# Loads spread singly over a head loop, its weight transposes at every third item, and one layer's expert transposes issued behind it

**Profile.** The page is one execution under the profiler, slowest core; times in us unless marked ns, Lnnn a source line. Parts: engine busy times, 40 slices in busy tenths (PEclk is TensorE's granted clock), DMA queues, the critical chain, the costliest instruction groups (busy, mean ns, idle before and its releaser), DMA issues.

```text
span 517.5 us, 11526 instructions
## 1 busy us (share of the span) xinstructions
PE 476.7 (92%) x4065; PEld 357.9 (69%) x4065; DVE 379.7 (73%) x980; ACT 394.8 (76%) x768; POOL 296.8 (57%) x244
## 2 busy tenths in 40 slices
PE   7668989999999999988999999989899888999993
PEld 6346767777777777766777777785567664766773
DVE  4857656776776776765766777758977789899987
ACT  4898778998998998977898899934635658777772
POOL 4577556787887887877698798731730001251102
PEclk9699999999999999999999999997989999999998
DMA  7589899999998899999999999970000003334211
GB/s 191 143 135 200 164 218 200 186 193 182 196 192 195 186 201 192 193 186 218 204 193 182 179 196 193 198 190 0 2 1 1 1 2 81 84 90 96 42 22 43
DMA packets 252473, 72.06 MB, mean 139 GB/s; under 512 B 234256, under 2 KB 251008, under 8 KB 252416
## 3 DMA queue, kind: packets, MB, share of 16 engines
q1 hardware_dynamic: 250512, 70.67, 69.4%
q10 hardware_dynamic: 1904, 0.66, 0.5%
HBM read 12.58 MB, written 0.52 MB: 25 GB/s over the span
## 4 chain that ended last, share of the span: by engine, by line
PE 37%; DVE 10%; ACT 4%; issue 3%; DMA 2%; POOL 2%; DVEq 0%; ACTq 0%; POOLq 0%
PE ps L1291 7%; PE ps L1309 3%; PE ps L1311 3%; PE ps L1310 3%; DMA ptT<-phl 2%; PE ps L1562 2%; PE ps L1564 2%; PE ps L1563 2%; PE ps L1547 2%; PE ps L1549 2%; PE ps L1548 2%; PE ps L1509 1%; PE ps L1219 1%; DVE mid L1132 1%; DVE x_cur L1015 1%
## 5 line engine op out<-in xcount | busy, mean ns | idle before, releaser
L415 POOL TENSOR_TENSOR phl<-probs,phl 128x768 f16<-128x768 f32 x128 | 210.2, 1643 | 70.0 <-ACT phl L577 69.5
L869 DVE TENSOR_REDUCE neg_max<-ps 128x1 f32<-128x768 f32 x128 | 121.8, 952 | 42.0 <-PE ps L1291 41.0
L569 ACT ACTIVATE probs<-ps,neg_max 128x768 f32<-128x768 f32 x128 | 115.6, 903 | 7.8 <-DVE neg_max L869 3.0
L577 ACT CAST phl<-probs 128x768 f16<-128x768 f32 x128 | 106.5, 832 | 11.5 <-DMA ptT<-phl 7.6
L1291 PE MATMUL ps<-kv,qkh 128*128 128x512 f16 (+1 forms) x512 | 105.5, 329 | 7.3 <-ACT qkh L563 4.2
L1309 PE MATMUL ps<-ptT,kv 128*128 128x256 f16 x384 | 104.7, 273 | 3.9 <-issue 2.5
L1311 PE MATMUL ps<-ptT,kv 128*128 128x256 f16 x384 | 104.7, 273 | 0.0
L1310 PE MATMUL ps<-ptT,kv 128*128 128x256 f16 x384 | 104.7, 273 | 0.0
L1291 PEld LDWEIGHTS ps<-kv,qkh 128*128 128x128 f16 x512 | 46.8, 98 | 28.7 <-ACT qkh L563 7.3
L1291 PE MATMUL ps<-kv,qkl 128*128 128x512 f16 (+1 forms) x256 | 63.2, 329 | 0.0
L410 POOL TENSOR_TENSOR rstd<-var_e,minus_half 128x4 f32<-128x4 f32 (+2 forms) x14 | 14.4, 1027 | 78.1 <-DVE var_e L799 67.6
(11 more groups left out here) (199 smaller groups left out, 966.6 us busy)
## 6 DMA issues: line engine op xcount, KB each, us to landing
ptT<-phl SPq DMA_TRANSPOSE x128, 3.6
w_in_sb<-in_L_ffn_w_in SPq DMA_DIRECT2D x16, 128.0 KB, 2.9
mid<-in_L_ffn_w_out SPq DMA_DIRECT2D x16, 128.0 KB, 2.8
w1n<-in_L_ffn_w SPq DMA_DIRECT2D x8, 256.0 KB, 3.4
w2n<-in_L_ffn_w SPq DMA_DIRECT2D x8, 256.0 KB, 3.4
w<-in_L_xattn_Wkv SPq DMA_DIRECT2D x1, 896.0 KB, 5.8
ctx_sb<-in_ctx SPq DMA_DIRECT2D x3, 256.0 KB, 6.9
w<-in_L_xattn_Wq SPq DMA_DIRECT2D x1, 448.0 KB, 3.2
```

What stands on the lines that cost most here:

```text
L415: pool.tensor_tensor(lo, probs[:, j, :], hi, ALU.subtract).then_inc(probs_low_ready, 1)
L569: nc.scalar.activation(probs[:, j, :], S_PS[j][:, 0:NK], ACT.Exp, bias=neg_max[:, j:j + 1], accum_out=den[:, 2 * (n % 8) + j, :]).then_inc ...
L577: nc.scalar.copy(phl[:, n % 2, j, 0:NK], probs[:, j, :]).then_inc(probs_high_ready, 1)
L869: nc.vector.tensor_reduce(neg_max[:, j:j + 1], S_PS[j][:, 0:NK], op=ALU.max, axis=AX.X, negate=True).then_inc(max_ready, 1)
```

**Old kernel.**

| what | value |
|---|---|
| time, median of 3 runs | 518.54 us (516.51 to 520.13) |
| profiled execution, its own time | 519.44 us |
| its span in the profile | 517.5 us |
| TensorE busy | 476.7 us (92%) |
| ScalarE busy | 394.8 us (76%) |
| VectorE busy | 379.7 us (73%) |
| GpSimd busy | 296.8 us (57%) |
| probabilities' exponentials, first and last start | 20.2 and 336.3 us |
| probability transposes | 128, each 3.6 us from issue to landing (median) |

**Computes.**

```python
x = x + L0_xattn(ctx, layernorm(x), ...)   # 16 heads of 64; 256 latents per batch, over 512 + 256 keys
x = x + L0_ffn(layernorm(x), ...)          # 8 experts: h = xt @ w_in[e].T; y += gate * (h @ w_out[e].T), no nonlinearity
x = x + L1_xattn(layernorm(x), ctx, ...)   # one head, gated
x = x + L1_ffn(layernorm(x), ...)          # 8 experts: y = gelu(x @ w1[e].T + b1[e]) @ w2[e].T + b2[e]
```

**Patch.** The eleven small loads, until now issued together at item 4, are issued one by one at items 6, 9, ..., 36. The first two experts' weights of layer 1 are loaded in halves at every other item from 21 to 35, in place of whole matrices at items 37 and 38. The parts of layer 0's second expert weights are made at two of every three items from item 33 on, and so one transpose of them is issued in every third item; the parts of layer 1's first two experts are made at eight named items, two of them ahead of the last of the former. The four transposes of these, and the eight loads of the second biases, are issued behind the loop. TensorE's wait for the last exponentials moves behind one item's attention and one projection.

```diff
--- before.py
+++ after.py
@@ -20,7 +20,9 @@
 PAIR_ITEMS = 2 * B
 E, FF = 8, 512
 PART_ITEM = 15
-PART_STEPS = 5 * E
+OUT_PART_ITEM = 33
+OUT_PART_GAP = 3
+EXPERT_PART_ITEMS = (50, 53, 56, 57, 58, 59, 61, 62)
 E_VECTOR = 5
 FT = FF // P
 LN_EPS = 1e-5
@@ -270,8 +272,10 @@
 
             return 6 if p == 1 else PAIR_ITEMS * (p - 1) + 4
 
-        free_items = [n for n in range(PART_ITEM, ITEMS) if n not in {pair_AB_item(p) for p in range(1, NPAIR)}]
-        part_steps = dict(zip(free_items, range(PART_STEPS)))
+        in_part_items = [n for n in range(PART_ITEM, OUT_PART_ITEM) if n not in {pair_AB_item(p) for p in range(1, NPAIR)}]
+        out_part_items = [OUT_PART_ITEM + OUT_PART_GAP * e + i for e in range(E) for i in range(2)]
+        part_steps = dict(zip([*in_part_items, *out_part_items, *EXPERT_PART_ITEMS], range(5 * E)))
+        high_parts = {k: i + 1 for i, k in enumerate(part_steps[n] for n in sorted(part_steps) if part_steps[n] % 2 == 0)}
         pairs_T = {pair_T_item(p): p for p in range(1, NPAIR)}
         pairs_AB = {pair_AB_item(p): p for p in range(1, NPAIR)}
 
@@ -295,16 +299,19 @@
             sp.wait_ge(ctx_loaded[1], 16)
             pair_weights(1, NPAIR, w_rest_loaded)
 
-            def small_loads():
-                for i, name in enumerate(("L0_ffn_w_gate", "L1_ffn_router_w")):
-                    load(sp, small[:, i * D:(i + 1) * D], A[name], small_loaded)
-                load(sp, b1n[:, :], A["L1_ffn_b1"].rearrange("e (t p) -> (e t) p", p=P), small_loaded)
-                for i, name in enumerate(("L1_xattn_norm_w", "L1_xattn_gate_b", "L1_ffn_ln_w", "L1_ffn_ln_b")):
-                    load(sp, rows1[:, i, :], A[name].partition_broadcast(P), rows1_loaded)
-                load(sp, rb_row[:, :], A["L1_ffn_router_b"].partition_broadcast(P), rows1_loaded)
-                load(sp, qk1w[:, 0, :], A["L1_xattn_q_w"], qk1w_loaded)
-                load(sp, qk1w[:, 1, :], A["L1_xattn_k_w"], qk1w_loaded)
-                load(sp, qk1w[:, 2, :], A["L1_xattn_gate_w"], qk1w_loaded)
+            def small_load(i):
+
+                if i < 2:
+                    load(sp, small[:, i * D:(i + 1) * D], A[("L0_ffn_w_gate", "L1_ffn_router_w")[i]], small_loaded)
+                elif i == 2:
+                    load(sp, b1n[:, :], A["L1_ffn_b1"].rearrange("e (t p) -> (e t) p", p=P), small_loaded)
+                elif i < 6:
+                    load(sp, qk1w[:, i - 3, :], A["L1_xattn_" + ("q_w", "k_w", "gate_w")[i - 3]], qk1w_loaded)
+                elif i < 10:
+                    name = ("L1_xattn_norm_w", "L1_xattn_gate_b", "L1_ffn_ln_w", "L1_ffn_ln_b")[i - 6]
+                    load(sp, rows1[:, i - 6, :], A[name].partition_broadcast(P), rows1_loaded)
+                else:
+                    load(sp, rb_row[:, :], A["L1_ffn_router_b"].partition_broadcast(P), rows1_loaded)
 
             def keys_back(b):
 
@@ -331,6 +338,16 @@
             def half_out(e, i):
                 f = slice(i * FF // 2, (i + 1) * FF // 2)
                 load(sp, w_out_sb[:, e, f], A["L0_ffn_w_out"][e][:, f], w_out_loaded[e // 4])
+
+            def expert_half(k):
+
+                e, w, i = k // 4, k // 2 % 2, k % 2
+                if w:
+                    f = slice(i * FF // 2, (i + 1) * FF // 2)
+                    load(sp, w2n[:, e, f], w2_v[:, e, f], w2_loaded[e])
+                else:
+                    t = slice(i * FT // 2, (i + 1) * FT // 2)
+                    load(sp, w1n[:, e, t, :], w1_v[:, e, t, :], w1_loaded[e])
 
             def w_out_T(e):
 
@@ -355,28 +372,24 @@
                 probs_T(n)
                 if n in (1, 3, 5):
                     keys_back((n + 1) // 2)
-                if n == B:
-                    small_loads()
+                if n % 3 == 0 and B < n <= B + 33:
+                    small_load(n // 3 - 2)
                 if B < n <= B + 2 * E:
                     half_in((n - B - 1) // 2, (n - B - 1) % 2)
                 if B + 2 * E < n <= B + 4 * E:
                     half_out((n - B - 2 * E - 1) // 2, (n - B - 2 * E - 1) % 2)
-                e = n - B - 4 * E - 1
-                if e in (0, 1):
-                    load(sp, w1n[:, e, :, :], w1_v[:, e, :, :], w1_loaded[e])
-                    load(sp, w2n[:, e, :], w2_v[:, e, :], w2_loaded[e])
+                if B + 2 * E < n <= B + 4 * E and n % 2:
+                    expert_half((n - B - 2 * E - 1) // 2)
                 k = part_steps.get(n - 1, -1)
                 if 2 * E <= k < 4 * E and k % 2:
                     w_out_T(k // 2 - E)
-                if k >= 4 * E and k % 2:
-                    expert_T(*divmod(k // 2 - 2 * E, 2))
-                if e == 2:
-                    sp.wait_ge(b2d_cleared, 1)
-                    for t in range(NT):
-                        load(sp, b2d[t * E:(t + 1) * E, t, :], A["L1_ffn_b2"], b2_loaded)
-
-            if max(part_steps) == ITEMS - 1:
-                expert_T(1, 1)
+
+            for e in range(2):
+                for w in range(2):
+                    expert_T(e, w)
+            sp.wait_ge(b2d_cleared, 1)
+            for t in range(NT):
+                load(sp, b2d[t * E:(t + 1) * E, t, :], A["L1_ffn_b2"], b2_loaded)
             for e in range(E):
                 if e >= 2:
                     expert_T(e, 0)
@@ -443,10 +456,10 @@
                     (e, w), s = divmod(k // 2 - 2 * E, 2), first_w_parts_ready
                     src = (w1n[:, e, :, :].rearrange("p t d -> p (t d)"), w2n[:, e, :])[w]
                     high, low = wparts[:, e, 2 * w, :], wparts[:, e, 2 * w + 1, :]
-                    pool.wait_ge((w1_loaded, w2_loaded)[w][e], 16)
+                    pool.wait_ge((w1_loaded, w2_loaded)[w][e], 32)
                     pool.wait_ge(w_outT_landed[2 * e + w], 32)
                 if k % 2:
-                    pool.wait_ge(w_part_high_ready, k // 2 + 1)
+                    pool.wait_ge(w_part_high_ready, high_parts[k - 1])
                     pool.tensor_tensor(low, src, high, ALU.subtract).then_inc(s, 1)
                 else:
                     pool.tensor_copy(high, src).then_inc(w_part_high_ready, 1)
@@ -621,7 +634,7 @@
 
                 for w in range(2):
                     src = (w1n[:, e % 2, :, :].rearrange("p t d -> p (t d)"), w2n[:, e % 2, :])[w]
-                    act.wait_ge((w1_loaded, w2_loaded)[w][e % 2], 16 * (e // 2 + 1))
+                    act.wait_ge((w1_loaded, w2_loaded)[w][e % 2], 16 * (e // 2 + 2))
                     act.wait_ge((expert_w1T_landed, expert_w2T_landed)[w][e % 2], 16 * (e // 2))
                     nc.scalar.copy(wparts[:, e % 2, 2 * w, :], src).then_inc(expert_w_high_ready, 1)
 
@@ -1406,13 +1419,13 @@
             for i in range(4):
                 pe.wait_ge(w_outT_landed[i], 32)
             pe.wait_ge(w_in_parts_ready, E)
-            pe.wait_ge(probs_ready, 2 * ITEMS)
             for n in range(ITEMS - 3, ITEMS):
                 for half in range(2):
                     attend(n, half)
                 e = 2 * (n - ITEMS + 3)
                 if n == ITEMS - 3:
                     project(n - 1)
+                    pe.wait_ge(probs_ready, 2 * ITEMS)
                 w_in_out(e)
                 if n == ITEMS - 1:
                     norm_T(4, 0, bank(0))
```

**Predicted.** TensorE was taken to set the head loop's pace (busy 39.85 of 40.00 us). Idle gaps of 1.67 + 0.65 + 2.02 + 0.78 + 1.44 = 6.6 us at most, taken as about 5.7, gave 512.8 us, 8 in 10 between 509.5 and 517.5.

**Effect.** The kernel now needs 1.5% less time.

| | before | after |
|---|---|---|
| median | 519.34 us of 4 runs | 511.52 us of 4 runs (510.50 to 512.56) |
| ratio | | 0.9847, 95% interval 0.9812 to 0.9882 |
| profiled execution's span | 517.5 us | 509.1 us |
| TensorE busy | 476.7 us | 471.6 us |

The kernel became 1.5% faster, about 7.9 us by the ratio. First the page of the kernel after: the engines' busy time (share of the span, instructions), and the group of ScalarE that writes the high parts of the probabilities (busy us, mean ns of one; idle time just before them).

A forecast was written before the change was run, and what follows sets the result against it.

The forecast's parts named there:

- The first term: Head loop, 68.94 and 73.10 us: TensorE idles of 1.67 and 0.65 us, put down to eleven small loads in one item, go.
- The last term: Loop's end: TensorE's 1.44 us wait for the last exponential goes, since the moved wait lets it attend first.
- The second term: Head loop, 230.27 and 237.42 us: idles of 2.02 and 0.78 us, put down to eight second-bias loads, go.
- The deduction of 0.9 us: Items 21 to 36: added loads on nearly full DMA queues may cost a fraction of a microsecond; 5.7 of 6.6 us taken.
- the strongest case against the change: Items 21 to 36: added loads push transposes behind TensorE; three stalls cost 8.4 us, time about 520.5 us.
- The 6.6 us that the prediction called the most the change could bring: Head loop and its end: 1.67 + 0.65 + 2.02 + 0.78 + 1.44 us of TensorE idle time removed, giving 512.0 us.
- the four expert transposes behind the loop should be free: Behind the head loop: the four moved transposes cost nothing, as the expert stages come much later.

**Why the prediction was right, and where one of its steps was not.**

The prediction was 512.8 us, faster; measured were 511.5 us when it was first run and 510.7 us when it was repeated, from 519 us before.

The main cause of the gain is that TensorE no longer stands still in the head loop for probability transposes that were late behind bursts of loads. TensorE sets the pace there, so each gap counted in full: 5.7 us of gaps left the loop, and it became 5.9 us shorter, 310.2 in place of 316.1 us from the first to the last exponential. The way runs over ScalarE, which waited 7.6 us for such transposes in the kernel before and not at all after. The moved wait for the last exponentials gave another 1.6 us.

The first term, 2.3 us for eleven small loads issued in one item: right in kind. With the small loads spread and the wait at the loop's end moved, and nothing else, the kernel took 514.85 us, a ratio of 0.9914 (0.9891 to 0.9937), and the gaps near 70 us were gone.

The last term, 1.44 us for the wait for the last exponentials: right in kind and size. From the last exponential to the norm's transposes it takes 15.8 to 16.2 us in the profiles with the moved wait, and 17.4 us in those without.

The second term, 2.8 us for the gaps near 230 us: the size was right, the reason given was not. The prediction put them down to eight bias loads that held the sync queue for 2.85 us, with the whole loads of layer 1's expert weights only standing ahead of them. Moved behind the loop alone, the bias loads brought nothing that the times show (519.53 us, ratio 1.0013, 0.9990 to 1.0037): a gap of 1.41 us stayed, and only the 0.78 and 0.54 us behind it went. With the expert weights alone loaded in halves over earlier items, and the bias loads left where they were, all gaps there went, and the kernel took 515.79 us, ratio 0.9933 (0.9910 to 0.9956). So the cause is the megabyte of loads that was issued within two items, and the bias loads cost TensorE time only on top of it. The rows could have told: the transpose that ended the first wait was issued at 224.13 us, 3.5 us behind its source, but before the first bias load at 228.41 us. The change moves both, so the sum came out right all the same; that was luck.

The deduction of 0.9 us, for stalls that the loads added to items 21 to 36 would bring back, was wrong in the other direction: none came. The DMA share there rose from 0.91 to 1.01, and TensorE stayed busy for 39.85 of 40.00 us. For the same reason the strongest case against the change, three new stalls of 2.8 us in those items, did not come about. A share near 1 did not mean that TensorE had to wait; what counted was whether an item's two transposes were in time, and one to three loads in an item left them so.

The 6.6 us that the prediction called the most the change could bring were too few. By the ratios it brought 7.9 us (6.1 to 9.8), and 8.6 us (6.7 to 10.5) when repeated; the two halves of the change measured apart, 3.5 us for the expert weights and 4.5 us for the small loads with the wait, add up to 8.0 us. The sum left out a third gap near 230 us (0.54 us), and it took each gap at its length in one profile, while the gaps differ between executions: the first near 230 us was 1.41, 2.02 and 3.91 us long in three profiles with the same loads, and the longest cost an estimated 2.7 us more through the clock. How long the gaps of the kernel before are on average, no run shows. That 512.8 us came so close is in part because the prediction started from 518.54 us, and the kernel before measured 519.34 us beside the change.

That the four expert transposes behind the loop should be free was right: they are issued from 336.1 to 341.8 us, and TensorE first uses their result at 405.2 us. What the thinner order of weight parts brings on top is open: with the old order of parts and everything else changed, the kernel took 511.93 us beside 510.65 us, intervals overlapping, with loops of the same length and without gaps.

Not foreseen were 1.5 us that the first pair of profiles shows between the norm and layer 1's attention (29.5 in place of 31.0 us). They go with the granted clock of the single execution (a mean of 0.94 in place of 0.83), and not with the change: in the kernel with the halves alone and in that with only the bias loads moved this stretch took 29.5 us at 0.94 too, and in a second profile of the change 30.25 us.

**What to carry to other kernels.**

Where one queue issues both the transfers that a loop waits for and the loads of later stages, spread the loads so that the steps carry no more than the slack of that queue (here an estimated 1.5 us in a step, which held one to three loads of up to 128 KB). A high DMA share did no harm here then; a burst over several steps did. One step over the slack was absorbed: 2.87 us of bias loads cost no gap where nothing stood ahead of them, and 4.5 us of loads and a weight transpose within two steps did. To name what caused a gap, take the transfer whose landing ended the wait, find its issue and when its source was ready, and look only at what was issued before it. Two neighbours in a queue are told apart by moving one of them at a time, since a change that moves both gives the same time under either story.

**What the runs showed of the hardware that was not expected.**

A gap of TensorE can cost more than its length. In one execution a gap of 3.91 us was followed by 5.5 us of work at a granted clock of 0.50, so that it cost an estimated 6.6 us; gaps of 2.02 and 2.62 us in other executions were not followed by a lower clock. The transpose whose landing ended such a gap took 4.42, 4.71 and 6.46 us in three executions, each time behind the same four loads, and from one execution to the next the gap grew by as much as the time from its ready source to its landing. Where the clock falls behind the loop differs between executions of one and the same kernel: two profiles of the change had spans of 509.1 and 512.5 us with loops of 310.2 us each. So single profiles here compare to about 3 us, and the stretches within them must be compared one by one.
